# An attention block on eight cores: VectorE's low parts of the heads moved behind the normalisation of the step

## The chip, the cores and the metric

The kernel runs on all 8 cores of one Trainium2 chip. Each core takes 16 of the 128 sequences and works alone; the cores exchange nothing. The metric is the device time of the slowest core in microseconds (us). Each core has a TensorE (in the profile PE, its weight loads PEld), a VectorE (DVE), a ScalarE (ACT), a GpSimd (POOL) and a SyncE (SP, here for transfers alone). Each works through its own list of instructions in the order in which they are written, and they wait for one another on semaphores.

## The reference

Per sequence of 64 tokens with 128 features, the reference computes a transformer block: normalised self-attention, normalised attention to a context of 96 features, and a gated feed-forward part, each added to its input.

```
attn(h, c): q = h @ Wq;  k = c @ Wk;  v = c @ Wv          # 16 heads of 64
            p = softmax(q k^T / 8)                          # 64 x 64 per head and sequence
            return concat(p v) @ Wo + bo
h = layernorm(x);  x = attn(h, h) + x
h = layernorm(x);  x = attn(h, context) + x
h = layernorm(x);  a, g = h @ Wp + bp
x = (a * gelu(g)) @ W2 + b2 + x
```

All is float32. x is (128, 64, 128), the context (128, 64, 96).

## The kernel before, in words

A core has 1024 tokens, that is 8 pairs of sequences (128 tokens each). The attention runs in 32 steps, 16 for each of the two attentions. A step `s` takes one pair and 8 of the 16 heads (a half). Four pairs are a group; a group's two halves are 8 steps. The feed-forward part follows the 32 steps.

Projections and output products are done three times, with operands split into a high part (fp32r, rounded) and a low part (the rest): high x high, high x low, low x high. The low part of the heads is made by VectorE in `heads_low`: heads_ps, the sum in PSUM, minus the high part that ScalarE has copied out of it.

The order of the work is written out by hand: each engine's block has a loop over the steps, and the calls in its body are the order on that engine. In step `s`:

- TensorE: `scores(s)`, `heads(s - 2)` (probabilities times values, into heads_ps), the turning of the output sum and of the normalised rows in a few steps, the projections for later steps, `turn(s - 1)` (transposes the probabilities), the values of the step, then chunks of `output` (heads times Wo) for an earlier half.
- ScalarE: `heads_high(s - 2)`, copies out of the first half of the step's projections, `exp(s)`, the other copies, the copy of the turned probabilities.
- VectorE: `less_max(s)` (row maximum, L553, and subtraction, L556), `heads_low(s - 2)` (L573), `normalise(s)` (row sums L562, reciprocal L564, multiplication L566). In steps 11, 19 and 26 (`SUM_TURN_AT`) also `add_residual` (L583) and `ln_stats` (L528, L531), from which GpSimd makes the normalised rows z (L318).

There is one heads_ps, one scores_ps and one turn_ps. So on TensorE `heads(s)` waits until `heads_low(s - 1)` has read heads_ps, and the first chunk of a half's `output` until that half's last `heads_low`:

```
wait(pe, heads_lo_done, s)                        # heads(s)
pe.wait_ge(heads_lo_done, HEADS_FOR[half, d])     # output(half, 0, d)
pe.wait_ge(probs_done, s + 1)                     # turn(s)
wait(pe, sub_done, s)                             # scores(s)
```

In the text `heads_low(13)` is the call for step 13, which VectorE runs in step 15, and the `heads` that wait for it are those of step 14, which TensorE runs in step 16, after that step's scores.

Of the kernel before, what the change touches and what calls it, by code (L numbers as in the profile page):

```python
# [147 lines left out]
def block_kernel(nc, x, ctxT, wq, wk, wv, wo, bo, wp, bp, w2, b2, ln_g, ln_b, out):  # L148
    with ExitStack() as stack:
# [87 lines left out]
        def norm_cols(k):  # L237
            _, g, first, n = NORMS[k]
            return slice(g * GTOK + first * P, g * GTOK + (first + n) * P)
# [4 lines left out]
        def turned_ps(m):  # L244
            return sum_as_turn if m < LAST else turn_ps[:, :, :]
# [49 lines left out]
        def _(pool):  # L295
# [8 lines left out]
            def ln_rstd(k):  # L304
                pool.wait_ge(stat_done, k + 1)
                _, _, i, n = NORMS[k]
                pool.tensor_tensor(var_eps[:, i:i + n], mean_var[:, i:i + n, 1], eps_sb[:, 0:n], ALU.add)\  # L307
                    .then_inc(eps_added, 1)
                pool.wait_ge(eps_added, k + 1)
                pool.tensor_tensor(rstd[:, i:i + n], var_eps[:, i:i + n], minus_half[:, 0:n], ALU.pow)\  # L310
                    .then_inc(rstd_done, 1)

            def ln_z(k):
                pool.wait_ge(rstd_done, k + 1)
                pool.wait_ge(ln_turned, k)
                _, g, first, n = NORMS[k]
                for i in range(first, first + n):
                    pool.tensor_scalar(z[:, i, :], xs[:, g * GPAIRS + i, :], mean_var[:, i, 0:1],  # L318
                                       rstd[:, i:i + 1], ALU.subtract, ALU.mult).then_inc(z_done, 1)
# [192 lines left out]
        def _(dve):  # L512
            def split_low(n, first, end):
                cols = slice(first, end)
                dve.wait_ge(split_hi[n], 1 if first == 0 else 2)
                dve.tensor_tensor(w_lo[n, 0][:, cols], w_raw[n][:, cols], f32(w_hi[n, 0][:, cols]), ALU.subtract)\
                    .then_inc(split_lo[n], 1)

            def ln_stats(k):
                _, g, first, n = NORMS[k]  # L520
                before = Z_AFTER[k] - n
                wait(dve, z_done, before)
                if k < BEHIND_SUM:
                    dve.wait_ge(x_loaded[k], 16)
                else:
                    dve.wait_ge(res_done, k - BEHIND_SUM + 1)
                for i in range(first, first + n):
                    dve.bn_stats(stats[:, i, :], xs[:, g * GPAIRS + i, :]).then_inc(raw_stat, 1)  # L528
                for i in range(first, first + n):
                    dve.wait_ge(raw_stat, before + i - first + 1)  # L530
                    aggr = dve.bn_aggr(mean_var[:, i, :], stats[:, i, :])  # L531
                aggr.then_inc(stat_done, 1)
# [15 lines left out]
            def less_max(s):  # L548
                sc = scores_ps[:, :, 0:4 * SEQ].rearrange("p r (g k) -> p r g k", k=SEQ)
                e = probs[:, s % 2, :, :].rearrange("p (r j) (b k) -> p r (j b) k", r=2, k=SEQ)  # L550
                top = row_max[:, s % 2, :].rearrange("p (r g) -> p r g", r=2)
                dve.wait_ge(scores_full, s + 1)
                dve.tensor_reduce(top, sc, AX_X, ALU.max).then_inc(max_done, 1)  # L553
                dve.wait_ge(max_done, s + 1)
                wait(dve, turn_full, s - 1)
                dve.tensor_tensor(e, sc, top.unsqueeze(3).to_broadcast([P, 2, 4, SEQ]), ALU.subtract)\  # L556
                    .then_inc(sub_done, 1)

            def normalise(s):
                e = probs[:, s % 2, :, :].rearrange("p h (b k) -> p (h b) k", k=SEQ)  # L560
                dve.wait_ge(exp_done, s + 1)
                dve.tensor_reduce(row_sum[:, s % 2, :], e, AX_X, ALU.add).then_inc(norm_sum_done, 1)  # L562
                dve.wait_ge(norm_sum_done, s + 1)
                dve.reciprocal(row_inv[:, s % 2, :], row_sum[:, s % 2, :]).then_inc(inv_done, 1)  # L564
                dve.wait_ge(inv_done, s + 1)
                dve.tensor_tensor(e, e, row_inv[:, s % 2, :].unsqueeze(2).to_broadcast([P, 8, SEQ]), ALU.mult)\  # L566
                    .then_inc(probs_done, 1)

            def heads_low(s):
                half, i = half_of(s), step_of(s)[2]  # L570
                dve.wait_ge(heads_hi_done, s + 1)
                cols = slice(i * P, (i + 1) * P)
                dve.tensor_tensor(heads_lo[:, half % 2, :, cols].rearrange("p c (b q) -> p b c q", q=SEQ),  # L573
                                  heads_ps[:, :, 0:4 * SEQ].rearrange("p b (c q) -> p b c q", q=SEQ),
                                  f32(heads_hi[:, half % 2, :, cols]).rearrange("p c (b q) -> p b c q", q=SEQ),
                                  ALU.subtract).then_inc(heads_lo_done, 1)

            def add_residual(m):
                G, first, n = SUMS[m]
                pairs = slice(G % 2 * GPAIRS + first, G % 2 * GPAIRS + first + n)  # L580
                dve.wait_ge(sum_turned, m + 1)
                dve.wait_ge(z_done, Z_AFTER[G + 1])
                dve.tensor_tensor(xs[:, pairs, :], turned_ps(m)[:, first:first + n, :], xs[:, pairs, :],  # L583
                                  ALU.add)\
                    .then_inc(res_done, 1)
# [22 lines left out]
            for s in range(STEPS):  # L608
                less_max(s)
                if s == 0:  # L610
                    split_low("wq", HCOL, INNER)
                if s in SUM_TURN_AT:
                    add_residual(SUM_TURN_AT[s])
                if s >= 2:
                    heads_low(s - 2)
                if s in SUM_TURN_AT:
                    ln_stats(SUM_TURN_AT[s] + BEHIND_SUM)
                normalise(s)
                if s == 0:
                    split_low("wv", 0, INNER)  # L620
                if s == 1:
                    ln_stats(2)
# [277 lines left out]
```

## Time and profile before

| what | value |
|---|---|
| time, median of 3 runs | 194.14 us (193.66 to 195.46) |
| time of the profiled execution | 192.62 us |
| its span, slowest core (number 5) | 190.7 us |
| spans of the eight cores | 188.4 to 190.7 us |
| PE busy | 179.0 us, 94% of the span |
| PEld busy | 150.9 us, 79% |
| DVE busy | 137.2 us, 72%, 280 instructions |
| ACT busy | 126.8 us, 66% |
| POOL busy | 67.5 us, 35% |
| mean granted TensorE clock, core 5 | 0.991 (the other cores 1.000) |

The span runs from the first to the last instruction of a core; the time of a run is a little longer. A timeline row holds the start from the beginning of the span, the length, engine, line, operation, what it writes and reads, and in brackets how long its engine had been idle before it and what ended that. A waits row holds who waited for whom, the total, how many times, and the longest.
### The profile page before, as it was taken

How to read it: one execution, taken by the hardware profiler on the slowest of the kernel's cores; microseconds unless marked ns; L12 is line 12 of the kernel's file. 1: busy time of each engine (PE TensorE's matmuls, PEld its weight loads, DVE VectorE, ACT ScalarE, POOL GpSimd, SP SyncE). 2: the span in 40 equal slices, each digit the busy share in tenths (PEclk: the TensorE clock that was granted, in tenths of full speed). 3: DMA queues.
4: the chain of work that ended last, by engine and by line, in shares of the span. 5: the costliest groups of instructions: out<-in, count | busy, mean ns of one | idle time of the engine just before them, and what ended most of it. 6: DMA issues, size and time to landing. Idle time of an engine off the chain costs nothing.

```text
span 190.7 us, 6815 instructions; the slowest of 8 cores (188.4 to 190.7 us)
## 1 busy us (share of the span) xinstructions
PE 179.0 (94%) x2884; PEld 150.9 (79%) x2884; DVE 137.2 (72%) x280; ACT 126.8 (66%) x238; POOL 67.5 (35%) x114
## 2 busy tenths in 40 slices
PE   6586999999999999999999999999998899999995
PEld 6585788787777778777777878778986788799994
DVE  1335887897766679887776798877749979764752
ACT  3348678888855567977775679777644966856350
POOL 1162049846424406284440072740006360054100
PEclk9969999999999999999999999999999999999999
DMA  5992570030000000000000000000000000000101
GB/s 138 213 295 70 134 243 0 5 115 3 0 5 0 3 3 0 3 0 3 5 3 0 3 2 3 3 3 0 3 0 3 5 3 3 0 3 0 43 18 55
DMA packets 4110, 6.67 MB, mean 35 GB/s; under 512 B 976, under 2 KB 2384, under 8 KB 4080
## 3 DMA queue, kind: packets, MB, share of 16 engines
q1 hardware_dynamic: 3648, 5.97, 11.5%
q8 instruction: 23, 0.38, 0.8%
q10 hardware_dynamic: 432, 0.27, 0.5%
q14 instruction: 7, 0.06, 0.1%
HBM read 5.71 MB, written 0.52 MB: 33 GB/s over the span
## 4 chain that ended last, share of the span: by engine, by line
PE 60%; DVE 13%; POOL 9%; issue 9%; ACT 4%; DMA 3%; ACTq 0%; POOLq 0%
PE proj_ps L654 10%; PE proj_ps L655 8%; PE proj_ps L656 8%; PE scores_ps L720 6%; POOL z L318 5%; PE heads_ps L747 5%; PE turn_ps L734 4%; PE heads_ps L804 4%; PE sum_ps L654 4%; PE sum_ps L656 3%; PE sum_ps L655 3%; DMA be_col<-in_ln_b 3%; DVE row_max L553 3%; DVE stats L528 2%; POOL h_lo L325 2%
## 5 line engine op out<-in xcount | busy, mean ns | idle before, releaser
L553 DVE TENSOR_REDUCE row_max<-scores_ps 128x8 f32<-128x512 f32 x32 | 22.0, 688 | 19.1 <-PE scores_ps L720 19.0
L438 ACT ACTIVATE heads_hi<-heads_ps 128x512 fp32r<-128x512 f32 x32 | 19.1, 597 | 24.5 <-PE heads_ps L747 24.4
L562 DVE TENSOR_REDUCE row_sum<-probs 128x8 f32<-128x512 f32 x32 | 21.9, 683 | 12.0 <-ACT probs L432 11.3
L720 PEld LDWEIGHTS scores_ps<-keys,queries 64*64 64x64 f32 x1024 | 17.9, 134 | 11.9 <-issue 6.3
L307 POOL TENSOR_TENSOR var_eps<-mean_var,eps_sb 128x2 f32<-128x2 f32 (+1 forms) x8 | 1.7, 208 | 65.5 <-DVE mean_var L531 65.5
L566 DVE TENSOR_TENSOR probs<-probs,row_inv 128x512 f32<-128x512 f32 x32 | 22.9, 717 | 1.1
L432 ACT ACTIVATE probs<-probs 128x512 f32<-128x512 f32 x32 | 20.0, 625 | 5.4 <-DVE probs L556 5.4
L573 DVE TENSOR_TENSOR heads_lo<-heads_ps,heads_hi 128x512 fp32r<-128x512 f32 x32 | 21.8, 681 | 2.3 <-ACT heads_hi L438 2.3
L720 PE MATMUL scores_ps<-keys,queries 64*64 64x64 f32 x1024 | 22.2, 224 | 0.9 <-ACT queries L422 0.9
L556 DVE TENSOR_TENSOR probs<-scores_ps,row_max 128x512 f32<-128x512 f32 x32 | 22.1, 692 | 1.1
L422 ACT ACTIVATE queries<-proj_ps 128x512 f32<-128x512 f32 x32 | 19.0, 593 | 5.9 <-PE proj_ps L656 5.8
L747 PE MATMUL heads_ps<-probsT,vals 64*64 64x64 f32 x1024 | 21.0, 219 | 1.6 <-ACT probsT L427 1.6
L422 ACT ACTIVATE keys<-proj_ps 128x512 f32<-128x512 f32 x32 | 18.9, 592 | 4.6 <-PE proj_ps L656 4.6
L747 PEld LDWEIGHTS heads_ps<-probsT,vals 64*64 64x64 f32 x1024 | 18.0, 135 | 2.4 <-ACT probsT L427 2.1
L734 PE MATMUL turn_ps<-ident,probs 128*128 128x128 f32 x128 | 19.4, 274 | 0.5 <-DVE probs L566 0.4
L422 ACT ACTIVATE vals<-proj_ps 128x512 f32<-128x512 f32 x32 | 19.3, 604 | 0.3
L427 ACT ACTIVATE probsT<-turn_ps 128x512 f32<-128x512 f32 x32 | 19.1, 595 | 0.0
L734 PEld LDWEIGHTS turn_ps<-ident,probs 128*128 128x128 f32 x128 | 15.3, 140 | 3.6 <-DVE probs L566 0.8
L654 PE MATMUL proj_ps<-h_hi,wq_hi 128*128 128x256 f32 (+1 forms) x44 | 16.5, 376 | 0.3
L318 POOL TENSOR_SCALAR z<-xs,mean_var,rstd 128x128 f32<-128x128 f32 x20 | 16.0, 811 | 0.6
L325 POOL TENSOR_TENSOR h_lo<-h_raw,h_hi 128x256 fp32r<-128x256 f32 x10 | 9.4, 955 | 18.6 <-ACT h_hi L407 18.6
L655 PE MATMUL proj_ps<-h_lo,wq_hi 128*128 128x256 f32 (+1 forms) x44 | 14.7, 334 | 0.0
(118 smaller groups left out, 420.7 us busy)
## 6 DMA issues: line engine op xcount, KB each, us to landing
wo_raw<-in_wo SPq DMA_DIRECT2D x2, 512.0 KB, 7.1
wq_raw<-in_wq SPq DMA_DIRECT2D x2, 256.0 KB, 6.7
wv_raw<-in_wv SPq DMA_DIRECT2D x1, 512.0 KB, 8.6
wq_raw<-in_wq SPq DMA_DIRECT2D x1, 512.0 KB, 3.7
wp_raw<-in_wp SPq DMA_DIRECT2D x1, 512.0 KB, 5.0
out_y<-xs SPq DMA_DIRECT2D x8, 64.0 KB, 1.6
c_raw<-in_ctxT SPq DMA_DIRECT2D x1, 384.0 KB, 9.5
wk_raw<-in_wk SPq DMA_DIRECT2D x1, 384.0 KB, 6.2
```

Source lines behind the costliest of these rows:

```text
L318: pool.tensor_scalar(z[:, i, :], xs[:, g * GPAIRS + i, :], mean_var[:, i, 0:1], rstd[:, i:i + 1], ALU.subtract, ALU.mult).then_inc(z_done, 1)
L422: act.activation(dst, src, ACT.Copy).then_inc(proj_done, 1)
L553: dve.tensor_reduce(top, sc, AX_X, ALU.max).then_inc(max_done, 1)
L556: dve.tensor_tensor(e, sc, top.unsqueeze(3).to_broadcast([P, 2, 4, SEQ]), ALU.subtract)\
L562: dve.tensor_reduce(row_sum[:, s % 2, :], e, AX_X, ALU.add).then_inc(norm_sum_done, 1)
L566: dve.tensor_tensor(e, e, row_inv[:, s % 2, :].unsqueeze(2).to_broadcast([P, 8, SEQ]), ALU.mult)\
L573: dve.tensor_tensor(heads_lo[:, half % 2, :, cols].rearrange("p c (b q) -> p b c q", q=SEQ), heads_ps[:, :, 0:4 * SEQ].rearrange("p b (c q ...
L654: pe.matmul(dst, l_hi, r_hi, start=start, stop=False)
L655: pe.matmul(dst, l_hi, r_lo, start=False, stop=False)
L720: mm = pe.matmul(scores_ps[c * SEQ:(c + 1) * SEQ, r, (2 * j + b) * SEQ:(2 * j + b + 1) * SEQ], queries[rows, chunk, cols], keys[rows, chun ...
L734: mm = pe.transpose(turn_ps[:, m, :], probs[:, s % 2, m, :], ident[:, :])
L747: mm = pe.matmul(heads_ps[r * DH:(r + 1) * DH, b, (2 * j + c) * SEQ:(2 * j + c + 1) * SEQ], vals[rows, s % 2, head * DH:(head + 1) * DH], ...
```

## The change

In VectorE's loop the call of `heads_low(s - 2)` moves from ahead of `normalise(s)` to behind it, and with it, in steps 11, 19 and 26, `ln_stats`, which stays behind `heads_low`. No instruction is added, removed or changed, and no semaphore.

```diff
                 if s in SUM_TURN_AT:
                     add_residual(SUM_TURN_AT[s])
+                normalise(s)
                 if s >= 2:
                     heads_low(s - 2)
                 if s in SUM_TURN_AT:
                     ln_stats(SUM_TURN_AT[s] + BEHIND_SUM)
-                normalise(s)
                 if s == 0:
                     split_low("wv", 0, INNER)
```

VectorE's list in an ordinary step, before, from the step's subtraction to the next step's row maximum:

```order
L556 TENSOR_TENSOR probs<-scores_ps,row_max 128x512 [waits turn_full,max_done]
L573 TENSOR_TENSOR heads_lo<-heads_ps,heads_hi 128x2x4x64 [waits heads_hi_done]
L562 TENSOR_REDUCE row_sum<-probs 128x8 [waits exp_done]
L564 RECIPROCAL row_inv<-row_sum 128x8 [waits norm_sum_done]
L566 TENSOR_TENSOR probs<-probs,row_inv 128x512 [waits inv_done]
L553 TENSOR_REDUCE row_max<-scores_ps 128x8 [waits scores_full]
```

The same stretch in the changed kernel:

```order
L556 TENSOR_TENSOR probs<-scores_ps,row_max 128x512 [waits turn_full,max_done]
L562 TENSOR_REDUCE row_sum<-probs 128x8 [waits exp_done]
L564 RECIPROCAL row_inv<-row_sum 128x8 [waits norm_sum_done]
L566 TENSOR_TENSOR probs<-probs,row_inv 128x512 [waits inv_done]
L573 TENSOR_TENSOR heads_lo<-heads_ps,heads_hi 128x2x4x64 [waits heads_hi_done]
L553 TENSOR_REDUCE row_max<-scores_ps 128x8 [waits scores_full]
```

`heads_lo` now stands behind three instructions of the step's softmax and behind the wait for ScalarE's exponential (`exp_done`), directly ahead of the next step's row maximum.

VectorE's list in step 11, one of three with a residual, before:

```order
L556 TENSOR_TENSOR probs<-scores_ps,row_max 128x512 [waits turn_full,max_done]
L583 TENSOR_TENSOR xs<-sum_ps,xs 128x512 [waits z_done,sum_turned]
L573 TENSOR_TENSOR heads_lo<-heads_ps,heads_hi 128x2x4x64 [waits heads_hi_done]
L528 BN_STATS stats<-xs 128x6 [waits res_done,z_done]
L528 BN_STATS stats<-xs 128x6 x3
L531 BN_AGGR mean_var<-stats 128x2 [waits raw_stat] x4
L562 TENSOR_REDUCE row_sum<-probs 128x8 [waits exp_done]
L564 RECIPROCAL row_inv<-row_sum 128x8 [waits norm_sum_done]
L566 TENSOR_TENSOR probs<-probs,row_inv 128x512 [waits inv_done]
L553 TENSOR_REDUCE row_max<-scores_ps 128x8 [waits scores_full]
```

And in the changed kernel:

```order
L556 TENSOR_TENSOR probs<-scores_ps,row_max 128x512 [waits turn_full,max_done]
L583 TENSOR_TENSOR xs<-sum_ps,xs 128x512 [waits z_done,sum_turned]
L562 TENSOR_REDUCE row_sum<-probs 128x8 [waits exp_done]
L564 RECIPROCAL row_inv<-row_sum 128x8 [waits norm_sum_done]
L566 TENSOR_TENSOR probs<-probs,row_inv 128x512 [waits inv_done]
L573 TENSOR_TENSOR heads_lo<-heads_ps,heads_hi 128x2x4x64 [waits heads_hi_done]
L528 BN_STATS stats<-xs 128x6 [waits res_done,z_done]
L528 BN_STATS stats<-xs 128x6 x3
L531 BN_AGGR mean_var<-stats 128x2 [waits raw_stat] x4
L553 TENSOR_REDUCE row_max<-scores_ps 128x8 [waits scores_full]
```

The softmax rows passed `heads_lo` and the statistics, which stand behind the multiplication now.

TensorE's list, the same in both kernels, at the end of step 13 and the beginning of step 14 (values of the step, an output chunk, the next scores, the next `heads`):

```order
L654 MATMUL proj_ps<-wv_hi,h_hi 128x512 [waits proj_done]
L655 MATMUL proj_ps<-wv_lo,h_hi 128x512
L656 MATMUL proj_ps<-wv_hi,h_lo 128x512
L654 MATMUL sum_ps<-heads_hi,wo_hi 128x512 [waits h_done,heads_lo_done]
L655 MATMUL sum_ps<-heads_lo,wo_hi 128x512
L656 MATMUL sum_ps<-heads_hi,wo_lo 128x512
L720 MATMUL scores_ps<-keys,queries 64x64 [waits sub_done,proj_done]
L720 MATMUL scores_ps<-keys,queries 64x64 x15
L747 MATMUL heads_ps<-probsT,vals 64x64 [waits heads_lo_done,proj_done,probsT_done]
```

Nothing moved here; the two places that wait for `heads_lo_done` are the output chunk and `heads`.

## Rows read from the trace of the kernel before

**Rows 1.** The page's first line: span of the slowest and of all cores.

```profile
span 190.7 us, 6815 instructions; the slowest of 8 cores (188.4 to 190.7 us)
```

**Rows 2.** Waits: engine, line, waited for: us in total, times, longest us.

```profile
DVE row_max L553 <- PE scores_ps L720: 19.0, 18, 4.9
...
PE turn_ps L734 <- DVE probs L566: 0.4, 1, 0.4
```

**Rows 3.** Timeline, step 15: start us, us, engine, line, what, [idle before <-releaser].

```profile
87.20 0.65 PE L747 MATMUL heads_ps<-probsT,vals 64*64 64x64 f32 x32
87.45 0.69 DVE L553 TENSOR_REDUCE row_max<-scores_ps 128x8 f32<-128x512 f32 x1 [0.38 <-PE scores_ps L720]
...
88.17 0.69 DVE L556 TENSOR_TENSOR probs<-scores_ps,row_max 128x512 f32<-128x512 f32 x1
...
88.78 0.68 DVE L573 TENSOR_TENSOR heads_lo<-heads_ps,heads_hi 128x512 fp32r<-128x512 f32 x1
88.78 0.60 ACT L422 ACTIVATE queries<-proj_ps 128x512 f32<-128x512 f32 x1 [0.27 <-PE proj_ps L656]
...
89.28 0.62 ACT L432 ACTIVATE probs<-probs 128x512 f32<-128x512 f32 x1
...
89.93 0.69 DVE L562 TENSOR_REDUCE row_sum<-probs 128x8 f32<-128x512 f32 x1 [0.47 <-ACT probs L432]
...
90.89 0.69 DVE L566 TENSOR_TENSOR probs<-probs,row_inv 128x512 f32<-128x512 f32 x1
...
91.72 0.65 PE L747 MATMUL heads_ps<-probsT,vals 64*64 64x64 f32 x32
```

**Rows 4.** Timeline, step 5: multiplication and the `heads` behind it.

```profile
42.31 0.69 DVE L566 TENSOR_TENSOR probs<-probs,row_inv 128x512 f32<-128x512 f32 x1
...
42.45 0.65 PE L747 MATMUL heads_ps<-probsT,vals 64*64 64x64 f32 x32
```

**Rows 5.** Timeline, step 17: first output chunk and the multiplication.

```profile
99.47 0.40 PE L654 MATMUL sum_ps<-heads_hi,wo_hi 128*128 128x512 f32 x1
...
99.94 0.69 DVE L566 TENSOR_TENSOR probs<-probs,row_inv 128x512 f32<-128x512 f32 x1
```

**Rows 6.** Timeline, step 31: `heads_low`, first output chunk, multiplication.

```profile
162.96 0.68 DVE L573 TENSOR_TENSOR heads_lo<-heads_ps,heads_hi 128x512 fp32r<-128x512 f32 x1
...
163.70 0.38 PE L654 MATMUL sum_ps<-heads_hi,wo_hi 128*128 128x256 f32 x1 [0.43 <-DVE heads_lo L573]
...
164.70 0.69 DVE L566 TENSOR_TENSOR probs<-probs,row_inv 128x512 f32<-128x512 f32 x1
```

**Rows 7.** Timeline, steps 11 to 13: from the exponential to the turning of z.

```profile
71.54 0.62 ACT L432 ACTIVATE probs<-probs 128x512 f32<-128x512 f32 x1
...
71.84 0.86 DVE L528 BATCH_NORM_STATS2 stats<-xs 128x6 f32<-128x128 f32 x4
...
72.90 0.66 DVE L562 TENSOR_REDUCE row_sum<-probs 128x8 f32<-128x512 f32 x1
...
73.29 0.65 PE L747 MATMUL heads_ps<-probsT,vals 64*64 64x64 f32 x32
...
74.44 0.68 DVE L553 TENSOR_REDUCE row_max<-scores_ps 128x8 f32<-128x512 f32 x1
74.48 3.13 POOL L318 TENSOR_SCALAR z<-xs,mean_var,rstd 128x128 f32<-128x128 f32 x4
...
77.51 0.69 DVE L566 TENSOR_TENSOR probs<-probs,row_inv 128x512 f32<-128x512 f32 x1
...
77.54 0.69 PE L747 MATMUL heads_ps<-probsT,vals 64*64 64x64 f32 x32 [0.25 <-ACT probsT L427]
...
78.17 0.66 PE L670 MATMUL sum_ps<-ident,z 128*128 128x128 f32 x4
```

**Rows 8.** Stretches of core 5: length, busy PE, PEld, DVE, ACT, POOL, PEclk.

```profile
8.00:9.50 1.50, 0.00 (x0) 0.00 (x0) 1.19 (x5) 1.47 (x4) 0.00 (x0) 1.00 0.93 288
10.50:12.00 1.50, 1.50 (x9) 1.50 (x9) 0.62 (x2) 0.28 (x1) 1.40 (x3) 0.50 1.04 351
```

## The prediction, made before the changed kernel ran

> **What bounds the kernel now.** I read the page's first line, then the waits, then one step in order of time. The slowest of the eight cores spans 190.7 us, the fastest 188.4 [rows 1]; the slowest, number 5, ran part of its start at the lower clock [rows 8]. The profiled execution took 192.62 us, so 1.92 us lie around the span, and it is 1.5 us under the median of the three runs, 194.14. The waits say that VectorE waits for TensorE and not the reverse: its row maximum waits 19.0 us in all for scores, while TensorE's turning of probabilities waits 0.4 us for VectorE [rows 2]. So TensorE's own queue sets the time, and a change of order on VectorE is free only as long as nothing that TensorE waits for becomes late.
>
> How much room there is shows in step 15, one of six alike (14, 15, 16, 22, 23, 24) [rows 3]. TensorE starts the products with the values (`heads`, for step 13) at 87.20 and the next ones (step 14's) at 91.72: a period of 4.52 us. Those at 91.72 wait, among others, for `heads_low(13)`, because both use heads_ps. Today it runs at 88.78 and is done at 89.46: 2.3 us of room. The multiplication ends at 91.58, 0.14 us ahead of 91.72. Whatever is put behind it, and takes over 0.14 us, is late.
>
> **The change, part by part.** Nothing is added or removed; 30 `heads_low` go behind the step's exponential, row sums, reciprocal and multiplication. Three costs follow.
>
> *1. The loop.* I take the distances from [rows 3], counted from the start of `heads`. The copy of queries, which waits for a projection that stands behind `heads` on TensorE, starts 1.58 us later. The exponential, behind that copy on ScalarE, starts at 2.08. Row sums start at 2.73, 0.03 behind its end, and the multiplication at 3.69. `heads_low` behind it has no data from it to wait for. For its start I take the nearest row: behind the subtraction, also without a wait, it starts 0.61 us after it. It lasts 0.68 us, and TensorE went on 0.06 us after the one `heads_low` that it waited for (162.96 + 0.68 = 163.64, then 163.70 [rows 6]). So the next `heads` can start 0.61 + 0.68 + 0.06 = 1.35 us after the multiplication starts, and 5.04 us after the previous `heads`, against 4.52. And this closes on itself: late `heads` make heads_hi, the copy, the exponential and the multiplication of the next step late by the same amount. Every step pays again.
> - Six steps as in [rows 3]: 0.52 each, **3.1 us**.
> - Steps 2, 4, 5 and 29 have a shorter period. In step 5 the multiplication starts at 42.31 and the next `heads` at 42.45 [rows 4]: 42.31 + 1.35 - 42.45 = 1.21 late. Four times 1.2: **4.8 us**.
> - Steps 3, 6, 7 and 30 lie between; none shorter than step 5, none with room for all 1.35. I take the middle between nothing and 1.2, 0.6 each: **2.4 us**.
>
> *2. The output projections.* In steps 9, 13, 17, 21 and 25 the first output chunk of a half waits for the same step's `heads_low`. In step 17 that chunk starts at 99.47 and the multiplication only at 99.94 [rows 5]: 99.94 + 1.35 - 99.47 = 1.82 us of standing. Everything behind it on TensorE, the next scores too, is shifted; in turn these steps have no second loss at `heads`. Five times 1.82: **9.1 us**. In step 31 the chunk went at 163.70 and the multiplication starts at 164.70 [rows 6]: 164.70 + 1.35 - 163.70 = **2.35 us**.
>
> *3. The steps with a residual (11, 19, 26).* There the row sums had stood behind `heads_low` and the statistics of the next normalisation [rows 7]. Now they start behind the exponential, 71.54 + 0.62 + 0.03 = 72.19 in place of 72.90, the multiplication 0.96 later [rows 3] at 73.15, and `heads` at 74.50 in place of 73.29: 1.2 late in spite of the earlier start. The statistics start 0.61 behind `heads_low`, at 74.37 in place of 71.84. They took 1.06 until the next instruction (71.84 to 72.90), so step 12's row maximum starts at 75.43 in place of 74.44, 0.99 late, and its multiplication with it: 77.51 + 0.99 + 1.35 - 77.54 = 2.3 late for the following `heads`. Three times 2.3: **6.9 us**. The normalised rows themselves become 2.53 late: z started at 74.48 and took 3.13, so it now ends at 80.14. The turning of z came 0.63 us behind `heads` (78.17 against 77.54), and now comes at 77.54 + 2.3 + 0.63 = 80.47. This cover of 0.33 us is thin; without it, up to 0.5 us in each of three steps would come on top.
>
> The sum is 3.1 + 4.8 + 2.4 + 9.1 + 2.35 + 6.9 = 28.7. The 0.4 us for which TensorE waited for a multiplication [rows 2] lies in step 26, whose multiplication now comes early: 28.3 us. GpSimd's and SyncE's queues are not reordered; the weight splits on GpSimd wait for the multiplication, which keeps its place in the loop.
>
> The unknown is the distance from the multiplication to `heads_low`. Some 26 late places hang on it. The lower end is 0.61 as used, since the row shows that distance with two equal tiles; an upper end is the 0.72 us between a row maximum and the subtraction that waits for it (87.45 to 88.17 [rows 3]), which makes 26 x 0.11 = 2.9 us more. The Trainium skill (VectorE: DVE Perf Modes, section "The DRAIN you can't avoid") says that the next operation starts only when the pipeline is empty, unless nothing holds it back. Taken strictly, 0.69 would stand for 0.61 and the sum would be some 2 us higher; the row speaks for 0.61, as 88.78 is before the subtraction's end at 88.86. Restarting TensorE after a wait may take some hundredths of a us more than the 0.06; slack at the tail may give 1 us back. So the forecast's own range is 27 to 32 us of loss.
>
> **The rivals.**
> - *The clock falls.* On core 5 TensorE did nothing from 8.00 to 9.50, and from 10.50 to 12.00 its granted clock was 0.50, that is 1.2 GHz [rows 8]; it is 2.3 us longer than the fastest [rows 1]. The new stalls at output chunks are 1.82 to 2.35 us, and there are six. If each cost a fall, 6 x 2.3 = 14 us come on top; with half of them, 222.4 + 7 = 229 us. Against it: all about these stalls is dense work, and in the loop now no granted clock under 1.00 is seen. The Trainium skill (TensorE: Matmul & The Clock Gate, section "HAM oscillation — how this bites in real kernels") describes just this, a loop whose every burst starts at the low clock because of the wait ahead of it. Chance 0.10.
> - *The loop does not close.* If late `heads` did not delay the exponential, only VectorE's own queue would count: maximum to subtraction 0.72, subtraction 0.69 and 0.03 to the exponential, 0.65 to row sums, 0.96 to the multiplication, then 0.61 and 0.61 to the next maximum, 4.27 in all, less than 4.52. The six steps would then lose nothing, and an output stall would be shorter by 0.4 us. That leaves 5 x 1.4, 2.35, about 1.2 in each residual step and 0.5 in each short one: some 15 us, 208 us. For it: scores stand ahead of `heads` on TensorE and are not held. Against it: the exponential starts 0.42 us after the subtraction's end and 0.50 behind the copy's start [rows 3], so ScalarE's order binds it today. Chance 0.07.
> - *Not slower.* The wait for heads_hi goes and the row sums come earlier; `heads_low` lies in time in which VectorE waited for scores anyway (0.38 us ahead of 87.45 [rows 3]). Three residual steps would give 0.7 us each, 192 us. It decides itself at one point: does `heads_low` end ahead of the next `heads`? With 0.14 us of room for 0.74 it doesn't. Chance 0.03.
>
> That VectorE's rows stay as they were is excluded: the order shows them moved in every step from the third on.
>
> **How the numbers follow.** The forecast has the chance 0.80. Against the profiled execution it is 192.62 + 28.3 = 220.9 us, against the median 194.14 + 28.3 = 222.4 us; I give the second, since runs are compared by their medians. Its own range is 219 to 227, from 192.62 + 27 to 194.14 + 32. With half of the clock's case the range reaches 230, and a little way toward the open loop 217; left out are that loop (0.07), no loss (0.03) and the outer half of the clock's case and of the forecast's ends (0.10). A difference of 1% is about what a measurement here tells from none. Slower by over that: 0.97; within it 0.02; faster 0.01.
>
> **What would show it.** Right: TensorE waits for `heads_low` in some twenty places at `heads` (0.5 to 1.2 us each) and in six or seven at output chunks (near 1.8); the period in step 15 is near 5.04; the row maximum's 19.0 us for scores shrinks to a few; the last `heads_low` chain runs multiplication, `heads_low`, `heads`, heads_hi, copy, exponential; the granted clock stays 1.00. Wrong: an exponential that starts right behind the subtraction (open loop), granted clocks of 0.50 behind output stalls, a statistics wait in TensorE's turning of z, or `heads` with no wait at all.

## The result, and the profile after

The changed kernel takes 227.38 us in the median (226.62 to 241.29, 4 runs). The kernel before, with the runs made beside the experiments, stands at 194.44 us (17 runs); at the first comparison it was 194.71. Comparisons leave out executions in which one half of the chip was disturbed or the time lay over 1.5% above the kernel's fastest: here the run of 241.29 (the other three have the median 226.93) and, further down, cores 4 to 7 in the profile of out_only and three of wait_first's five runs. The ratio is 1.166, with a 95% interval of 1.155 to 1.177: slower by 32 to 33 us, where 28 were forecast. The profiled execution took 227.82 us, 35.2 more than the one of before.

Two rows of its cores, the fastest and the slowest, with the span and the mean granted clock of TensorE:

```profile
core 2: 221.0 us, clock 0.985
core 3: 225.9 us, clock 0.962
```

No core runs at a mean of 1.00 any more, where seven of eight did. The cores now spread over 4.9 us, and the metric takes the slowest.

From the waits of the slowest core, number 3:

```profile
DVE row_max L553 <- PE scores_ps L720: 24.2, 12, 5.3
...
PE heads_ps L747 <- DVE heads_lo L573: 16.6, 19, 1.9
...
PE sum_ps L654 <- DVE heads_lo L573: 11.6, 7, 2.3
```

Before, TensorE waited for `heads_low` once, 0.43 us [rows 6]. Now it waits 19 times at `heads` and 7 times at an output chunk, 28.2 us in all: most of the loss, on the engine that set the time.

The step that answers to [rows 3], step 15, on core 3 (a timeline):

```profile
99.91 0.69 PE L747 MATMUL heads_ps<-probsT,vals 64*64 64x64 f32 x32 [0.43 <-DVE heads_lo L573]
...
100.67 0.60 ACT L438 ACTIVATE heads_hi<-heads_ps 128x512 fp32r<-128x512 f32 x1 [1.72 <-PE heads_ps L747]
101.55 0.60 ACT L422 ACTIVATE queries<-proj_ps 128x512 f32<-128x512 f32 x1 [0.28 <-PE proj_ps L656]
102.04 0.62 ACT L432 ACTIVATE probs<-probs 128x512 f32<-128x512 f32 x1
...
102.70 0.69 DVE L562 TENSOR_REDUCE row_sum<-probs 128x8 f32<-128x512 f32 x1 [1.60 <-ACT probs L432]
...
103.65 0.69 DVE L566 TENSOR_TENSOR probs<-probs,row_inv 128x512 f32<-128x512 f32 x1
...
104.26 0.68 DVE L573 TENSOR_TENSOR heads_lo<-heads_ps,heads_hi 128x512 fp32r<-128x512 f32 x1
...
105.06 0.59 PEld L747 LDWEIGHTS heads_ps<-probsT,vals 64*64 64x64 f32 x32 [0.54 <-issue]
...
105.09 0.69 PE L747 MATMUL heads_ps<-probsT,vals 64*64 64x64 f32 x32 [0.43 <-DVE heads_lo L573]
```

This is the forecast's loop, link by link: `heads`, heads_hi, the copy, the exponential, the row sums, the multiplication, `heads_low` 0.61 us after the multiplication's start, and the next `heads`. Its period is 105.09 - 99.91 = 5.18 us, against 4.52 before and 5.04 forecast. VectorE stands still 1.60 us ahead of the row sums; before, `heads_low` ran in that time. Two links are longer than forecast. `heads` start 0.15 us after `heads_low` ends (104.94), not 0.06. And where they have waited, the 32 matmuls take 0.69 us in place of 0.65, so that their results come 0.04 us later.

### The profile page after: what moved, and what is told of

Its sections match the earlier page's. It is cut to its first block, busy times and chain, and to the rows that moved or that the text cites. A ratio compares the mean times of both kernels' runs of the same rounds, so it can differ in the third digit from the quotient of the medians.

```text
span 225.9 us, 6815 instructions; the slowest of 8 cores (221.0 to 225.9 us)
## 1 busy us (share of the span) xinstructions
PE 189.7 (84%) x2884; PEld 157.0 (69%) x2884; DVE 137.2 (61%) x280; ACT 126.9 (56%) x238; POOL 69.1 (31%) x114
## 4 chain that ended last, share of the span: by engine, by line
PE 48%; DVE 29%; ACT 12%; issue 8%; DMA 2%; POOL 0%; POOLq 0%
PE heads_ps L747 9%; DVE row_sum L562 8%; ACT probs L432 8%; DVE heads_lo L573 7%; PE proj_ps L654 7%; DVE probs L566 6%; PE proj_ps L656 5%; PE proj_ps L655 5%; PE sum_ps L654 4%; PE scores_ps L720 4%; PE heads_ps L804 3%; PE sum_ps L656 3%; PE sum_ps L655 3%; DVE row_inv L564 3%; DMA xs<-in_x 2%
## 5 line engine op out<-in xcount | busy, mean ns | idle before, releaser
L747 PE MATMUL heads_ps<-probsT,vals 64*64 64x64 f32 x1024 | 22.9, 230 | 16.6 <-DVE heads_lo L573 16.6
L553 DVE TENSOR_REDUCE row_max<-scores_ps 128x8 f32<-128x512 f32 x32 | 21.9, 683 | 24.2 <-PE scores_ps L720 24.2
L747 PEld LDWEIGHTS heads_ps<-probsT,vals 64*64 64x64 f32 x1024 | 19.6, 142 | 19.1 <-issue 19.0
L654 PE MATMUL sum_ps<-heads_hi,wo_hi 128*128 128x512 f32 (+1 forms) x40 | 15.9, 397 | 11.6 <-DVE heads_lo L573 11.6
L720 PE MATMUL scores_ps<-keys,queries 64*64 64x64 f32 x1024 | 22.7, 227 | 0.9 <-ACT queries L422 0.9
L654 PEld LDWEIGHTS sum_ps<-heads_hi,wo_hi 128*128 128x128 f32 x40 | 8.1, 203 | 15.8 <-DVE heads_lo L573 14.6
L318 POOL TENSOR_SCALAR z<-xs,mean_var,rstd 128x128 f32<-128x128 f32 x20 | 17.9, 907 | 0.6
L654 PE MATMUL proj_ps<-h_hi,wq_hi 128*128 128x256 f32 (+1 forms) x44 | 17.0, 386 | 0.0
```

The source lines that it names most:

```text
L654: pe.matmul(dst, l_hi, r_hi, start=start, stop=False)
L720: mm = pe.matmul(scores_ps[c * SEQ:(c + 1) * SEQ, r, (2 * j + b) * SEQ:(2 * j + b + 1) * SEQ], queries[rows, chunk, cols], keys[rows, chun ...
L747: mm = pe.matmul(heads_ps[r * DH:(r + 1) * DH, b, (2 * j + c) * SEQ:(2 * j + c + 1) * SEQ], vals[rows, s % 2, head * DH:(head + 1) * DH], ...
```

## The experiments

Three kernels split the change by steps; `OUTPUT_AT` is (7, 9, 13, 17, 21, 25, 31), the steps in which a first output chunk waits.

```diff
-                normalise(s)
-                if s >= 2:
-                    heads_low(s - 2)
-                if s in SUM_TURN_AT:
-                    ln_stats(SUM_TURN_AT[s] + BEHIND_SUM)
+                early = s in OUTPUT_AT or s in SUM_TURN_AT   # out_only: s not in OUTPUT_AT; res_only: s not in SUM_TURN_AT
+                if early and s >= 2:
+                    heads_low(s - 2)
+                if early and s in SUM_TURN_AT:
+                    ln_stats(SUM_TURN_AT[s] + BEHIND_SUM)
+                normalise(s)
+                if not early and s >= 2:
+                    heads_low(s - 2)
...
```

**The ordinary steps alone (loop_only).**

> The low heads stand behind the multiplication in all steps but those with a first output chunk (7, 9, 13, 17, 21, 25, 31) and those with a residual (11, 19, 26), which keep the old order. Theory 'every step pays again': late heads make the exponential late, so each moved step loses on its own. By the changed kernel's trace 0.65 us in each of 14, 15, 16, 22, 23, 24 (3.9), about 1.35 in 2, 4, 5, 29 and 12, 20 (8), about 1 in 3, 6, 27, 30 (4): 15 to 16 us more than before, near 210 us. Rival 'one shift': the first late step of each stretch pays and the following ones find everything shifted with them: some seven stretches at about 1 us, 201 to 203 us. Clock theory: without stalls at output chunks no granted clock of 0.50 after the first 20 us.

Measured: 210.51 us, ratio 1.080 (1.072 to 1.087), 16 us more. A part of it is falls of the clock: the three cores without one, in the run of 208.66 us, span 203.1 to 204.1 us, some 15 above the 188.7 of before. TensorE's wait for `heads_low` at `heads`, on core 4:

```profile
PE heads_ps L753 <- DVE heads_lo L574: 14.4, 16, 2.3
```

Of the twenty moved steps sixteen make TensorE wait, and each of these pays anew: step 15 and step 16 each take 5.18 us from scores to scores, against 4.52 and 4.53. One shift for all is excluded. Four moved steps (8, 10, 18 and 28) cost nothing: steps 9, 11, 19 and 29 take as long as before. The expectation on the clock missed: without a moved step at an output chunk, seven of the eight cores still show one or two falls of the clock after the first 20 us (core 4 one, at 159.8 us). On core 3, `heads` stood for 2.25 us until 161.65 (stretches: length, busy us of PE, PEld, DVE, ACT, POOL, granted clock, DMA):

```profile
160.00:163.10 3.10, 1.45 (x39) 1.41 (x40) 2.76 (x5) 1.36 (x4) 0.32 (x1) 1.00 0.00 0
163.20:166.60 3.40, 3.40 (x15) 3.11 (x15) 2.21 (x4) 3.08 (x6) 1.71 (x2) 0.50 0.02 5
```

So stalls at `heads` are enough.

**The steps with a first output chunk alone (out_only).**

> Only the steps with a first output chunk (7, 9, 13, 17, 21, 25, 31) get the new order. Theory 'the chunk waits': step 7 about 0.9 us, five steps near 1.9, step 31 near 2.3: 12 to 13 us more, 207 us, plus about 1.6 us for each fall of the clock behind such a stall, so up to 213 on the slowest core. Rival 'the loop alone costs': under 4 us. Clock theory: granted clock 0.50 for some us behind two or more of the seven stalls, on some cores more than on others.

Measured: 210.49 us, ratio 1.081 (1.075 to 1.087), between the expected 207 and 213; the loop alone, under 4 us, is excluded. The waits of core 2:

```profile
PE sum_ps L660 <- DVE heads_lo L574: 12.2, 7, 2.8
```

There are seven waits of 12.2 us in all. Step 9 takes 7.15 us from scores to scores against 5.22, 1.93 more, the forecast's 1.82 and a little. Cores 0 to 3 all show a fall of the clock near 175 us, behind the longest stall, that of step 31.

**The residual steps alone (res_only).**

> Only the three residual steps (11, 19, 26) get the new order, low heads and statistics both behind the multiplication. Theory: each loses 1.2 to 1.4 us at the next heads, once, since the step behind it has the old order again: 3.6 to 4.2 us, 198.5 us. Rival 'the statistics bind': z is 2.5 us late and TensorE's turning of z waits for it, 1.5 us more in each: 8 us, 203 us. With the two other parts the sum should be near 32 us, the whole change's loss without falls of the clock.

Measured: 200.08 us, ratio 1.028 (1.022 to 1.033): 5.6 us, between the two. The waits of core 4 say why:

```profile
PE heads_ps L752 <- DVE heads_lo L573: 3.3, 3, 1.1
PE sum_ps L675 <- POOL z L318: 2.3, 6, 0.4
```

3.3 us are the late `heads`, a little under the expected 3.6 to 4.2. The other 2.3 us, 0.76 in each of the three steps, are the turning of z, which the forecast had called covered by 0.33 us. In the whole change the cover holds: no core's waits there have such a row, as the following step's late `heads` shift the turning too. Here the following step has the old order, its `heads` come in time, and the late statistics lie open. Both theories had a part; neither was right alone.

The three parts make 16.0 + 16.0 + 5.6 = 37.6 us, the whole 32.9 by its median. They don't add: 2.3 us of res_only are covered in the whole, and each part brings falls of the clock of its own. How the 4.7 us between the two sums divide was not worked out.

**Products in the stalls (warm_out).** The stall ahead of each first output chunk is filled with seven products that nobody reads:

```diff
+                if s in OUTPUT_AT:
+                    pe.wait_ge(sub_done, s + 1)
+                    for _ in range(7):
+                        pe.matmul(scores_ps[:, 0, 0:P], ident[:, :], ident[:, :], start=True, stop=True)
                 for chunk in OUT_AT.get(s, ()):
                     output(*chunk)
```

> The changed kernel with seven products of the identity on TensorE (into scores_ps, free there) in the stall ahead of each first output chunk; they change no result. Theory 'the clock falls because of the stalls': the falls behind output stalls go, all cores span 219 to 221.5 us, time 221 to 223.5. Rival 'the falls have another cause' (power, the start): the same granted clocks and 227 us, or more if the products delay the chunk (7 x 0.22 = 1.5 us, less than the stall of about 2).

Measured: 225.09 us, ratio 1.155 (1.148 to 1.162), about 2 us better than the change without them and above the expected 221 to 223.5. First the changed kernel's own clock on core 3 (stretches as above), then step 17 with the products on core 1:

```profile
113.00:116.00 3.00, 1.36 (x6) 0.78 (x6) 2.18 (x4) 1.46 (x4) 0.00 (x0) 1.00 0.00 0
116.00:119.40 3.40, 3.40 (x69) 2.55 (x67) 0.54 (x1) 0.00 (x0) 0.00 (x0) 0.50 0.00 0
```

```profile
112.48 1.73 PE L834 MATMUL scores_ps<-ident 128*128 128x128 f32 x14
113.56 0.68 DVE L574 TENSOR_TENSOR heads_lo<-heads_ps,heads_hi 128x512 fp32r<-128x512 f32 x1
114.30 0.50 PE L655 MATMUL sum_ps<-heads_hi,wo_hi 128*128 128x512 f32 x1
```

Without the products TensorE was busy 1.36 of 3.00 us, and then ran at 0.50, 1.2 GHz, through a stretch of dense work. With them it works until 114.21, the chunk starts 0.06 us behind `heads_low` as before, and the clock stays at 1.00. In that profile the falls of 92 to 118, 140 to 166 and 193 to 198 us, which the changed kernel showed, are gone from all cores. Left are falls at the start on five cores and one near 174 us on two, behind a stall of 1.93 us at `heads` in step 28, which has no products. Core 1 has no fall in its work and spans 219.1 us at a mean clock of 1.000; the slowest, number 2, spans 223.0 at 0.985.

So stalls cause the falls, and VectorE's order alone, without them, costs 219.1 - 188.7 = 30.4 us of span, of which 0.6 are the products in step 7, where the stall is shorter than they are. The time fell less than expected: in the profiled run the slowest core still had a fall at the start.

**The order of three waits (wait_first).**

```diff
+                wait(pe, heads_lo_done, s)
                 pe.wait_ge(probsT_done, s + 1)
                 pe.wait_ge(proj_done, NTH["v", s, 0, None] + 1)
-                wait(pe, heads_lo_done, s)
```

> The changed kernel with one line moved on TensorE: heads(s) waits for heads_lo_done first, not last. In the changed kernel's trace the heads start 0.146 us behind the low heads' end where they wait for them with two other semaphores ahead in the list, the output chunk, with that wait alone, 0.06. Theory 'the place in the list sets the release': 23 releases at 0.06 in place of 0.146, the period of step 15 goes from 5.18 to 5.09, 2 us less in all on a core without falls of the clock. Rival 'the matmul's form sets it' (64x64 float32 against 128x512): 0.146 and 5.18 stay, time unchanged within the noise.

Measured: 227.59 us in the median of 5 runs (225.22 to 238.67). The two that can be compared took 225.22 and 225.88 us, against 226.62 to 227.82 for the changed kernel: some 1.4 us less, near the expected 2, but two runs are too few for a verdict. The profile is clear; step 15 to 16 on core 5:

```profile
101.78 0.68 DVE L573 TENSOR_TENSOR heads_lo<-heads_ps,heads_hi 128x512 fp32r<-128x512 f32 x1
...
102.52 0.56 PEld L747 LDWEIGHTS heads_ps<-probsT,vals 64*64 64x64 f32 x32 [0.47 <-DVE heads_lo L573]
102.52 0.69 PE L747 MATMUL heads_ps<-probsT,vals 64*64 64x64 f32 x32 [0.34 <-DVE heads_lo L573]
```

`heads_low` ends at 102.46 and `heads` start at 102.52: 0.06 in place of 0.15, with the same matmuls. The weight load is now said to wait for `heads_low`, where it was "issue" in the changed kernel's row above. Step 15 takes 5.07 us in place of 5.17. All nineteen waits at `heads` on this core end so, where those of the changed kernel end after 0.15. So the place in the list of waits sets the release, not the matmul's form. The expectation said that the first output chunks have this wait alone, but by the code only step 17's does; the six others have one or two waits more, with `heads_lo_done` written first. All seven start 0.06 us behind `heads_low` in the changed kernel, which speaks for the place as well.

**Half way (mid).** `heads_low` is called inside `normalise`, between row sums and reciprocal:

```diff
                 dve.tensor_reduce(row_sum[:, s % 2, :], e, AX_X, ALU.add).then_inc(norm_sum_done, 1)
+                if s >= 2:
+                    heads_low(s - 2)
                 dve.wait_ge(norm_sum_done, s + 1)
                 dve.reciprocal(row_inv[:, s % 2, :], row_sum[:, s % 2, :]).then_inc(inv_done, 1)
```

> The low heads stand between row sums and reciprocal, not behind the multiplication; the statistics stay behind the multiplication. Theory 'a deadline': by the distances of the changed kernel heads could start 2.78 + 0.61 + 0.68 + 0.15 = 4.22 us behind the previous ones, under 4.52: steps 14 to 16 and 22 to 24 lose nothing, steps 2, 4, 5, 12, 20, 29 (period near 3.8) 0.4 each, the output chunks in 9, 13, 17, 21, 25 0.9 each, step 31 1.4, the residual steps near 4 in all with the late statistics: 12 us, 206 to 208 us with a fall of the clock or two. Rival 'any place behind the exponential costs the same, as it is the exponential's lateness that hurts': 225 us or more.

Measured: 206.99 us, ratio 1.069 (1.062 to 1.076), inside the expected 206 to 208. Step 14 on core 4:

```profile
88.56 0.68 DVE L575 TENSOR_TENSOR heads_lo<-heads_ps,heads_hi 128x512 fp32r<-128x512 f32 x1
...
89.75 0.65 PE L747 MATMUL heads_ps<-probsT,vals 64*64 64x64 f32 x32
```

`heads_low` ends at 89.24, half a us ahead of the next `heads`, which don't wait for it: steps 15 and 16 take 4.52 and 4.53 us again. Step 9, with a chunk, takes 6.18, 0.96 more than before (0.9 expected); step 5 takes 4.47, 0.66 more (0.4 expected). So what counts in each step is a deadline: half the delay costs nothing in ordinary steps and half in those with a chunk.

**The start (before_warm).** The kernel before, with `WARM_UP = (11, 8)` in place of `(11, 3)`.

> The kernel before with 8 in place of 3 identity products behind the first turned rows, where TensorE then waits 0.9 to 2.65 us for the first low parts. Theory 'the slowest core is one whose clock fell at the start': on the profiled executions 0 to 5 of 8 cores show the granted clock 0.50 near 10 us and span some 2 us more; with the gap filled fewer fall, and the median goes from 194.5 to 192 to 193.5 (about 1% less). Rival 'the gap ahead of the turned rows decides it, or the late load of x': unchanged, 194 to 195; if the products delay the projections, up to 0.3 us more.

Measured: 193.56 us, ratio 0.998 (0.995 to 1.002): no difference in time. Yet the first half of the theory holds. With three products the mean granted clock is 0.991 or less on 72 of 136 cores (17 runs, 3 to 7 cores in each), with eight on 15 of 96 (12 runs). So fewer cores fall; but in 11 of the 12 runs at least one still does, in the profiled run at 11.5 us, and the slowest core sets the time. What makes that one fall, the load of x or the gap ahead of the turned rows, was not taken further.

**All mended (warm_wait).** The changed kernel with the products, eight of them at the start, and the wait moved first.

> The changed kernel with the identity products in the output stalls, 8 of them at the start, and the wait for the low heads first in heads(s). Theory: what is left is VectorE's order alone, without falls of the clock and with the shorter release: 188.7 + 28.5 = 217 us span on a core without a fall, time 219 to 222. Rival 'falls come back elsewhere' (behind the residual steps): single cores 2 us longer, time 222 to 225.

Measured: 225.01 us (221.81 to 225.27), ratio 1.156 (1.146 to 1.165). The one core without a fall spans 217.9 us, 1.2 less than warm_out's 219.1; the earlier release is the one change in the steps between the two. The clock of the seven others fell near 175 us, and of two of these at the start as well. The rival was right here: with the output stalls filled, the stall at `heads` in step 28, behind the third residual step, takes over.

No version beat the kernel before.

## Why the prediction was right, and by how much it missed

227.38 us lie inside 217 to 230, and the main part of the way there was the forecast's: the loop closes through ScalarE's order, late steps pay again, output chunks stand, and no gain comes from the earlier row sums. But 222.4 was 5 us low, and the time lies at the upper end of the forecast's own 219 to 227. What put it there is mostly the clock, which the sum left out.

The table goes by the forecast's own terms. Losses are taken from scores to scores, against core 0 of before. They are those of core 2 in the changed kernel, and of core 1 in warm_out for steps 17, 18, 31 and the tail, where core 2's clock fell:

| term | forecast | measured |
|---|---|---|
| steps 2 to 6 and the chunk of step 7 | 3.6 + 1.8 | 6.1 |
| six steps as step 15 | 3.1 | 3.9 (6 x 0.65) |
| chunks in 9, 13, 17, 21, 25 | 9.1 | 9.6 (5 x 1.91) |
| residual steps, less the 0.4 in step 26 | 6.5 | 6.4 |
| steps 29, 30 and the chunk of 31 | 1.2 + 0.6 + 2.35 | 3.6 |
| sum | 28.3 | 29.6 |
| falls of the clock | a rival of its own | some 3 more |

- **The release was mis-sized.** The forecast took 0.06 us from step 31's output chunk, where this wait is written first of two, for `heads`, where it is written last of three. It was 0.15, and 0.04 more for the restart. That is 0.13 us at each late `heads`, and the six ordinary steps show it whole: 0.65 for 0.52. The forecast had allowed for this in its range, not in its sum. Part of it is hidden in the sum by luck: other terms were a little too large, as the last one before the sum. The distance of 0.61 from the multiplication to `heads_low`, which it had called the unknown, was exact (103.65 to 104.26).
- **The clock was taken for an alternative, and came on top.** The rival had the chance 0.10, with 2.3 us for each fall; the sign of being right, a clock that stays at 1.00, failed, and the sign of being wrong, clocks of 0.50 behind output stalls, came. In the changed kernel every core has two to five falls, those at the start included, and stalls at `heads` cause them too (loop_only). Core 3, with five, spans 225.9, core 2, with two, 221.0: 4.9 us for three, 1.6 each. What the forecast held against it, that no clock under 1.00 is seen in the loop, was said of a loop in which TensorE had stood for 1.0 us at most. The Trainium skill (TensorE: Matmul & The Clock Gate, section "HAM oscillation — how this bites in real kernels") describes work that begins slowly because of the wait ahead of it. Here the trace agrees, at a part of the stalls and not at every one: the eight cores have 56 stalls of 1.6 us or more behind the start, and 19 falls.
- **A second sign was wrong.** The row maximum's wait for scores was to shrink from 19.0 us to a few; it is 24.2 on core 3, in 12 pieces and not 18, and 19.9 on core 2, which has fewer falls. In the ordinary steps it is gone, but where TensorE stands at a chunk the next scores come late, up to 5.3 us.
- **The cover of z held, but not as reckoned.** The forecast had z end 0.33 us ahead of the turning. On core 2 z takes 3.59 us in place of 3.13 (82.82 to 86.41), and ends 0.07 us behind the turning's start at 86.34. What saves it is that the turning goes in four parts, each with a wait for its own quarter of z, and the last part starts at 86.73, 0.32 us behind z's end. That the two margins are so alike is luck. In res_only the same turning waits.
- **The open loop and "not slower" are excluded** by the period of 5.18 and by the 19 waits at `heads`.

Left open is what decides at which stall a core's clock falls; it differs from core to core with the same program. The falls' share in the median, some 3 us, is not measured but left over: 32 to 33 us less the 29.6 of the table.

## What to carry to other kernels

Before an instruction is moved behind others on an engine with idle time, look for who waits for it and when: here a pass of 0.68 us had 0.14 us left behind the multiplication and 2.3 us where it stood. Follow the late consumer around: if what it delays is needed by the instructions that now stand ahead, the loss comes back in every step. Where the metric is the slowest of several cores, stalls of the matrix engine can cost a second time through its clock, as here some 3 us.

## What the runs showed of the hardware

- An instruction of TensorE with three waits starts 0.146 us behind the event when that wait stands last in the list (`heads` in the changed kernel) and 0.055 us when it stands first (wait_first).
- In or behind a stall of 1.6 to 2.3 us TensorE's granted clock falls to 0.50 on some cores and not on others (19 falls at 56 such stalls of the changed kernel; before one fall it had been busy 1.36 of 3.00 us), for about 1.6 us of loss each. Products that nobody reads, put into six of these stalls, keep it at 1.00 there on all eight cores (warm_out).
